# Grouped attention with its norm inside the pipeline and its mask added by VectorE; experts chosen sixteen samples at a time

## The chip, the core and the metric

The kernel runs on one core of a Trainium2 chip. Its time is the device time of one execution in microseconds (us). A core has TensorE (PE; its weight loads are listed apart as PEld), VectorE (DVE), ScalarE (ACT), GpSimd (POOL) and SyncE (SP), each with its own instruction stream; they wait for one another by semaphores. About 0.2% of this kernel's time is what a measurement can tell from no change.

## What is computed

64 samples of T = 113 tokens, D = 256 features, pass through: a patch projection and a state-space mixer, an attention over routed heads, a grouped attention, and a mixture of experts. Each of the last three is added to its input. The change touches the last two:

```python
def _layernorm(x): return (x - mean(x)) / sqrt(var(x) + 1e-5)       # over 256 features

# grouped attention: 16 query heads, 4 key heads, 64 wide
q, k, v = x @ Wq, x @ Wk, x @ Wv;  k, v repeated 4 times;  q, k = rope(q), rope(k)
att = einsum('bhtd,bhsd->bhts', q, k) / sqrt(64)
att = where(tril, att, -inf);  att = softmax(att);  y = (att @ v) @ Wo

# experts: 8 experts, 2 per token, 8 groups of 8 samples, capacity 128 in a group
probs = softmax(x @ w_router);  gate, idx = top_k(probs, 2)
priority = cumsum(one_hot(idx)) * one_hot(idx) - 1           # the slot in the expert
expert_out = gelu(dispatched @ wi) @ wo;  out = combine(expert_out, gate)
```

## The kernel before, in words

The program is a row of blocks; at each block's end all engines meet. The last three: the norm of the grouped attention, the grouped attention itself, the choice of experts; then the experts.

**Norm block** (`Norm`, helpers at L798 to L908). Sixteen quads of four samples: SP loads a quad (L78, L79), VectorE takes statistics (L62, L67), GpSimd the root (L844), VectorE normalises (L867), TensorE transposes (L888), ScalarE copies the result to `g_xnt`, which holds all 64 samples (L908).

**Attention block** (`grouped_attention`). `in_steps` writes every engine's stream as steps: in step i, each engine runs its list of stages, and a stage with lag n works on sample i-n. Streams are in order, so the list is the order. Eight steps are unrolled in a loop. SP first issues nine weight loads (L1384 to L1391); TensorE and VectorE wait for all of them. In step i TensorE does, in this order: every fourth step the keys of four samples (L1542, `wk`, lag 0), transposes of the weights of a head group (L1600, lag 7), then into the score banks `psc` the causal mask by four bf16 matmuls (L1582), which start the accumulation, and half of the scores on top (L1588, lag 5), transposes, a quarter of the queries of four samples (L1542, `wq`), the weighted values (L1610), transposes, the other half of the scores, transposes, the output projection (L1621, lag 8), the values (L1570, lag 6), and weighted values. VectorE: residual (L1528, lag 9), rope of keys (L1491 to L1494), softmax sum and reciprocal (L1518, L1522, lag 6), rope of queries, then the maximum of the scores (L1510) and their difference from it into `pr` (L1513), both read from `psc`. ScalarE: exponentials (L1463) between the copies of the transposes (L1470) and of the products (L1477). GpSimd: rotations (L1429 to L1438), the softmax division (L1447), and a copy of the current sample's columns (L1442).

TensorE's waits that matter: the next scores wait until the difference has left `psc` (`d_sh`); the first query part of four samples waits for the rope of keys (`d_km`); the output projection waits for the rope of queries of its step (`d_qm`), since both use the bank `px`.

**Choice of experts** (`choose`). Quads again: load, statistics (L62 to L70), root on GpSimd (L1771 to L1774), scaling on ScalarE (L1790), transposes and router logits on TensorE (L1826, L1836). After eight quads, `pick` on VectorE chooses for 32 samples in a chain of 56 small instructions (L1886 to L1932); then GpSimd sends each of the 32 samples to its two experts' places, two indirect DMAs a sample (L1675), with the roots of the second half between them. The second half is picked meanwhile, and its 32 samples are sent in the next block, beside the experts' matmuls.

Of the kernel before, what the change touches and what calls it, by code (L numbers as in the profile page):

```python
# [8 lines left out]
ALU = mybir.AluOpType  # L9
# [1261 lines left out]
KV = 4  # L1271
# [4 lines left out]
def grouped_phase(nc, io, idf, h_in, h_out, places):  # L1276

    with ExitStack() as ctx:
        m = Memory(nc, ctx, "g_")
        xnt = m.sb("xnt", [P, KD, SAMPLES * T])  # L1280
        with ExitStack() as inner:
            n = Memory(nc, inner, "gn_")
            pt = [n.ps(f"pt{b}", [P, KD, 512]) for b in (0, 1)]
            norm = Norm(n, xnt, pt)
            block = inner.enter_context(nc.Block())

            @block.sync
            def _(sp):
                norm.sync(sp, h_in)

            @block.gpsimd
            def _(pool):
                norm.gpsimd(pool)

            @block.scalar
            def _(act):
                norm.scalar(act)

            @block.tensor
            def _(pe):  # L1300
                norm.tensor(pe, idf)

            @block.vector
            def _(dve):
                norm.vector(dve)

        with ExitStack() as inner:
            grouped_attention(nc, Memory(nc, inner, "ga_"), inner, io, idf, xnt, h_in, h_out, places)


def grouped_attention(nc, m, ctx, io, idf, xnt, h_in, h_out, places):
    N, LEAD, UNROLL = SAMPLES, 16, 8
# [6 lines left out]
    idb = m.sb("idb", [P, P], BF16)  # L1319
    mask = m.sb("mask", [P, REP, T], BF16)  # L1320
# [4 lines left out]
    xcur = [m.sb(f"xcur{b}", [P, KD, T]) for b in (0, 1)]  # L1325
# [7 lines left out]
    h = [m.sb(f"h{b}", [P, D]) for b in range(UNROLL)]  # L1333
# [16 lines left out]
    g_x = m.sem("g_x")  # L1350
    t_v = m.sem("t_v")
    a_v = m.sem("a_v")
    t_sc = m.sem("t_sc")
    d_mx = m.sem("d_mx")
# [11 lines left out]
    loaded = [m.sem(f"loaded{b}") for b in range(UNROLL)]  # L1366
    stored = [m.sem(f"stored{b}") for b in range(UNROLL)]
    CORE, EXP, TURN, OUT, END = 5, 6, 7, 8, 9
    block = ctx.enter_context(nc.Block())
    scored = psc[0:T, :, 0:C].rearrange("p g (r t) -> p g r t", r=REP)  # L1370

# [9 lines left out]
    def _(sp):  # L1381
        for tile, name in ((wq[:].rearrange("p k r a c -> p k (r a c)"), "gwq"),
# [24 lines left out]
        for t in range(UNROLL):  # L1407
            sp.wait_ge(stored[t], 32 * (N // UNROLL))
# [826 lines left out]
```

## Time and profile before

| | us |
|---|---|
| median of 3 runs (4586.84 to 4593.23) | 4591.37 |
| the profiled execution | 4583.86 |
| its span, first to last instruction | 4582.1 |
| PE busy | 3674.0 (80%) |
| DVE busy | 2992.7 (65%) |
| POOL busy | 2418.8 (53%) |
| ACT busy | 1973.0 (43%) |

Busy shares are averages over blocks of different kind; what a block is worth is read from the timeline of that block. In the timeline, a row is one or several like instructions: start, duration, engine, line, what is written from what, and in brackets the idle time before with what ended it. The norm block begins at 2722 us, the attention block at 2782, the choice of experts at 3813, the experts at 3986.

### The profile page before, as it was taken

Reading aid. Unit: us, or ns where it says so; the run is one execution under the profiler, and the core shown is the slowest. Engines: PE = TensorE matmul, PEld = TensorE weight load, DVE = VectorE, ACT = ScalarE, POOL = GpSimd, SP = SyncE. Lnnn points to the kernel's source line nnn. Section 1 sums busy time; section 2 is a strip of 40 time slices with the busy share of each in tenths; the row PEclk is TensorE's granted clock in tenths of the full one; section 3 lists DMA queues with packets and bytes.
Section 4 is the critical chain, followed back from the end, with each engine's and each line's share of the span. In section 5 each row is a group of like instructions: output and inputs, shape, how many; then the busy total and the mean of one; then the engine's idle time right before and its main releaser. Section 6 shows DMA issues by size and latency. Waiting matters only on the chain. (4 is left out here: it accounts for less than half of the span.)

```text
span 4582.1 us, 58665 instructions
## 1 busy us (share of the span) xinstructions
PE 3674.0 (80%) x17806; PEld 2248.7 (49%) x17806; DVE 2992.7 (65%) x3876; ACT 1973.0 (43%) x3772; POOL 2418.8 (53%) x1778
## 2 busy tenths in 40 slices
PE   4788878877777888766788865999999995498990
PEld 2344434433333444335666653666666664366660
DVE  2988998989988899895566665666665655200112
ACT  4666666666666666641233331333333342221210
POOL 4777777777777777772222223444444432730225
PEclk8999999989989999996788876999999996599995
DMA  2000000000000000003011022000000002442656
GB/s 68 14 22 22 22 22 19 11 22 22 18 18 22 22 22 13 9 8 97 22 29 31 29 62 57 20 27 23 27 23 27 24 29 62 150 165 94 177 143 147
DMA packets 167141, 211.06 MB, mean 46 GB/s; under 512 B 15472, under 2 KB 151344, under 8 KB 166640
## 3 DMA queue, kind: packets, MB, share of 16 engines
q1 hardware_dynamic: 153424, 171.00, 12.3%
q0 software_dynamic: 12288, 33.57, 3.0%
q10 hardware_dynamic: 1184, 3.58, 0.2%
q8 instruction: 109, 1.79, 0.2%
q14 instruction: 136, 1.11, 0.1%
HBM read 137.52 MB, written 70.58 MB: 45 GB/s over the span
## 5 line engine op out<-in xcount | busy, mean ns | idle before, releaser
L340 POOL TENSOR_TENSOR m_dbu<-m_du,m_bs 128x904 f32<-128x904 f32 x512 | 1080.0, 2120 | 281.7 <-DVE m_hs L552 274.7
L552 DVE TENSOR_TENSOR_SCAN m_hs<-m_da,m_dbu 128x904 f32<-128x904 f32 x512 | 1041.8, 2035 | 78.6 <-ACT m_da L484 62.1
L674 PE MATMUL m_py<-m_hs,idf 128*128 128x452 f32 x2048 | 949.4, 589 | 1.2 <-DVE m_hs L565 1.2
L484 ACT ACTIVATE m_da<-m_delta,m_nega 128x448 f32<-128x448 f32 x1024 | 604.9, 627 | 206.2 <-DVE m_hs L552 195.3
L565 DVE TENSOR_TENSOR m_hs<-m_hs,m_pc 128x904 f32<-128x904 f32 x512 | 560.9, 1095 | 66.7 <-PE m_pc L665 51.8
L674 PEld LDWEIGHTS m_py<-m_hs,idf 128*128 128x128 f32 x2048 | 421.6, 207 | 261.8 <-issue 240.4
L1447 POOL TENSOR_TENSOR ga_pr<-ga_pr,ga_rec 113x1808 f32<-113x1808 f32 x64 | 205.5, 3211 | 558.2 <-DVE ga_rec L1522 558.2
L665 PE MATMUL m_pc<-m_bc,m_sel 96*128 96x452 bf16 x512 | 195.2, 381 | 264.5 <-DVE m_hs L565 264.4
L2100 DVE COPY ex_ans<-ex_pd 128x512 f32<-128x512 f32 x32 | 22.1, 692 | 461.0 <-PE ex_pd L2153 461.0
L1518 DVE TENSOR_REDUCE ga_tot<-ga_pr 113x16 f32<-113x1808 f32 x64 | 130.3, 2036 | 295.3 <-ACT ga_pr L1463 295.3
L1470 ACT ACTIVATE ga_prt<-ga_ptr 113x452 f32<-113x452 f32 x256 | 140.1, 547 | 328.4 <-PE ga_ptr L1600 324.3
L665 PEld LDWEIGHTS m_pc<-m_bc,m_sel 96*128 96x128 bf16 x512 | 50.3, 98 | 437.5 <-DVE m_hs L565 418.3
L473 ACT ACTIVATE m_bs<-m_pp 128x452 f32<-128x452 f32 x256 | 139.6, 545 | 239.9 <-PE m_pp L661 239.9
L1621 PE MATMUL ga_px<-ga_wo,ga_ot 128*113 128x256 f32 x1024 | 236.5, 384 | 0.6 <-ACT ga_ot L1477 0.6
L2142 PE MATMUL ex_pu<-ex_xt,e_wi 128*128 128x512 f32 x512 | 227.5, 603 | 2.3 <-ACT ex_xt L2083 2.3
L2153 PE MATMUL ex_pd<-e_wo,ex_hid 128*128 128x256 f32 x1024 | 225.0, 380 | 1.4 <-ACT ex_hid L2088 1.4
L630 PE MATMUL m_pp<-m_xnt,m_w 128*128 128x452 f32 x512 | 218.1, 548 | 5.8 <-ACT m_upad L405 2.9
L2088 ACT ACTIVATE ex_hid<-ex_pu 128x512 f32<-128x512 f32 x128 | 76.4, 597 | 337.1 <-PE ex_pu L2142 337.1
L1542 PE MATMUL ga_px<-g_xnt,ga_wq 128*128 (+1 forms) x512 | 211.6, 557 | 12.3 <-DVE ga_qm L1494 7.5
L661 PE MATMUL m_pp<-m_bc,m_sel 96*128 96x452 bf16 x256 | 103.7, 405 | 137.1 <-ACT m_bs L473 68.4
L1180 DVE TENSOR_SCALAR ra_wsel<-r_wqkv,r_picks 128x384 f32 x256 | 137.4, 537 | 108.8 <-issue 71.8
L2153 PEld LDWEIGHTS ex_pd<-e_wo,ex_hid 128*128 128x128 f32 x1024 | 193.2, 190 | 30.0 <-ACT ex_hid L2088 3.0
(264 smaller groups left out, 6805.1 us busy)
## 6 DMA issues: line engine op xcount, KB each, us to landing
e_wi<-in_ewi SPq DMA_DIRECT2D x16, 1024.0 KB, 5.1
e_wo<-in_ewo SPq DMA_DIRECT2D x16, 1024.0 KB, 7.7
m_patches<-in_patches SPq DMA_DIRECT2D x16, 768.0 KB, 5.8
places<-ga_zero SPq DMA_DIRECT2D x64, 128.0 KB, 1.7
ex_tok<-places SPq DMA_DIRECT2D x16, 512.0 KB, 8.8
answers<-ex_ans SPq DMA_DIRECT2D x16, 512.0 KB, 9.4
h<-m_fresh SPq DMA_DIRECT2D x16, 448.0 KB
m_h<-h SPq DMA_DIRECT2D x16, 448.0 KB
```

The lines of the kernel that those rows point to most:

```text
L340: pool.tensor_tensor(dbu[i % 4][:], du[b][:, 2 * jp:2 * jp + 2].rearrange("p j s t -> p j (s t)"), bs[:, n, :].unsqueeze(1).to_broadcast([ ...
L484: ins = act.activation(da[i % 2][:, j * C:(j + 1) * C].rearrange("p (s t) -> p s t", s=QUAD)[:, :, 1:T], delta[b][:, 2 * jp + j, :, 1:T], ...
L552: dve.tensor_tensor_scan(cell[:].rearrange("p j c -> p (j c)"), da[i % 2][:, 0:2 * C], dbu[i % 4][:].rearrange("p j c -> p (j c)"), 0.0, A ...
L565: dve.tensor_tensor(cell[:], cell[:], pc[:, 0:C].unsqueeze(1).to_broadcast([P, 2, C]), ALU.mult)\
L630: ins = pe.matmul(pp[:, 0:C], weight[:, k, j * P:(j + 1) * P], xnt[:, k, :], start=(k == 0), stop=(k == KD - 1))
L665: pe.matmul(pc[:, 0:C], sel[:, NS + i % NS, :], bc[b][:], start=True, stop=True).then_inc(t_c, 1)
L674: ins = pe.matmul(py[:, j, 0:C], idf[:, :], hs[i % 4][:, j, :], start=(n == 0), stop=(n == NS - 1))
L1447: pool.tensor_tensor(tile, tile, rec[0:T, :].unsqueeze(2).to_broadcast([T, KV * REP, T]), ALU.mult)\
L1542: ins = pe.matmul(px[:, a, 0:C], w[:, k, a, :], xnt[:, k, cols], start=(k == 0), stop=(k == KD - 1))
L1621: ins = pe.matmul(px[0:T, 1, 0:D], ot[t % 2][:, x, r, :], wo[:, x, r, :], start=(x == 0 and r == 0), stop=(x == 1 and r == REP - 1))
L2142: ins = pe.matmul(pu[f % 2][:], wi[b][:, k, f * P:(f + 1) * P], xt[b][:, k, :], start=(k == 0), stop=(k == KD - 1))
L2153: ins = pe.matmul(pd[r][:, g % 2, :], hid[b][:, f, g * P:(g + 1) * P], wo[b][:, f, :], start=(f == 0), stop=(f == FT - 1))
```

## The change

The norm block is gone. Its work is spread over the attention's steps as stages: SP loads a sample (lag 0), VectorE takes its statistics, GpSimd makes 1/sqrt and the shift by four small instructions (lag 1), ScalarE scales (lag 1), TensorE transposes into `ptr` and ScalarE copies to a ring of 16 samples (lag 2). All stages of the attention get 7 steps more lag (`BASE`), and 16 steps are unrolled. The values read the ring, so GpSimd's copy is gone. The weights are loaded from ScalarE's queue. The mask is no longer a matmul: VectorE adds it while it moves the scores out of `psc`, and the maximum and the difference read that result in SBUF. In `choose`, 32 samples become 16: four picks, two of them before or beside the first sends; roots of quads 8 to 15 stand after samples 0 to 3 and 11 to 14.

```diff
-    N, LEAD, UNROLL = SAMPLES, 16, 8
+    N, LEAD, UNROLL, TILES = SAMPLES, 16, 16, 8
+    STATS, ROOT, SCALE, XT, BASE = 0, 1, 1, 2, 7
     CORE, EXP, TURN, OUT, END = 5, 6, 7, 8, 9
+    XT_TO_TURN = BASE + TURN - XT
...
+        in_steps(sp, [(BASE + END + 4, store), (BASE + END + 4, clear), (0, load_norm), (BASE + CORE, load)], N, 2 * LEAD, UNROLL)
...
+        def root(s, t):
+            b = t % 4
+            pool.wait_ge(d_st, s * 2 + 2)
+            wait(pool, a_xn, s - 3)
+            pool.tensor_tensor(back[b][0:T, :], mv[b][0:T, 0:1], consts[0:T, 2:3], ALU.mult).then_inc(g_rstd, 1)
+            pool.tensor_tensor(rstd[b][0:T, :], mv[b][0:T, 1:2], consts[0:T, 0:1], ALU.add).then_inc(g_rstd, 1)
+            pool.wait_ge(g_rstd, s * 4 + 2)
+            pool.tensor_tensor(rstd[b][0:T, :], rstd[b][0:T, :], consts[0:T, 1:2], ALU.pow).then_inc(g_rstd, 1)
+            pool.wait_ge(g_rstd, s * 4 + 3)
+            pool.tensor_tensor(back[b][0:T, :], back[b][0:T, :], rstd[b][0:T, :], ALU.mult).then_inc(g_rstd, 1)
...
-        in_steps(pool, [(1, rotate_keys), (1, rotate_queries), (EXP, normal), (CORE, current)], N, LEAD, UNROLL)
+        in_steps(pool, [(BASE + 1, rotate_keys), (BASE + 1, rotate_queries), (BASE + EXP, normal),
+                        (ROOT, root)], N, LEAD, UNROLL)
...
+        def scaled(s, t):
+            act.wait_ge(g_rstd, s * 4 + 4)
+            wait(act, t_xt, s - 3)
+            act.activation(xn[t % 4][0:T, :], nh[t % TILES][0:T, :], ACT.Identity, scale=rstd[t % 4][0:T, 0:1],
+                           bias=back[t % 4][0:T, 0:1]).then_inc(a_xn, 1)
...
+        in_steps(act, [(BASE + TURN, turned(0)), (BASE + EXP, weigh(0)), (BASE + TURN, turned(1)),
+                       (BASE + EXP, weigh(1)), (XT, normal_turned), (BASE + TURN, turned(2)), (BASE + TURN, outs(0)),
+                       (BASE + TURN, turned(3)), (BASE + EXP, values), (BASE + TURN, outs(1)), (SCALE, scaled)],
...
+        def normalise(s, t):
+            dve.wait_ge(nloaded[t % TILES], rounds(s, t) + 32)
+            wait(dve, g_rstd, s * 4 - 12)
+            wait(dve, d_st, s * 2)
+            dve.bn_stats(stats[0:T, :], nh[t % TILES][0:T, :]).then_inc(d_st, 1)
...
+            dve.bn_aggr(mv[t % 4][0:T, :], stats[0:T, :]).then_inc(d_st, 1)
...
         def shift(s, t):
+            tile = pr[t % 4][0:T, :, :, :]
             dve.wait_ge(t_sc, s + 1)
-            dve.tensor_reduce(top[0:T, :, :], scored, AX_X, ALU.max).then_inc(d_mx, 1)
+            wait(dve, t_tr, (s - 3) * 4)
+            dve.tensor_tensor(tile, scored, mask[0:T, :].unsqueeze(1).unsqueeze(1).to_broadcast([T, KV, REP, T]), ALU.add)\
+                .then_inc(d_masked, 1)
+            dve.wait_ge(d_masked, s + 1)
+            dve.tensor_reduce(top[0:T, :, :], tile, AX_X, ALU.max).then_inc(d_mx, 1)
             dve.wait_ge(d_mx, s + 1)
-            wait(dve, t_tr, (s - 3) * 4)
-            dve.tensor_tensor(pr[t % 4][0:T, :, :, :], scored, top[0:T, :, :].unsqueeze(3).to_broadcast([T, KV, REP, T]),
+            dve.tensor_tensor(tile, tile, top[0:T, :, :].unsqueeze(3).to_broadcast([T, KV, REP, T]),
                               ALU.subtract).then_inc(d_sh, 1)
...
+        in_steps(dve, [(BASE + END, residual), (BASE, rope_keys), (BASE + EXP, inverse), (BASE, rope_queries),
+                       (BASE + CORE, shift), (STATS, normalise)], N, LEAD, UNROLL)
...
+        def turn_normal(s, t):
+            pe.wait_ge(a_xn, s + 1)
+            wait(pe, a_xt, s)
+            wait(pe, a_tr, (s - XT_TO_TURN) * 4 + 2)
+            for k in range(KD):
+                ins = pe.transpose(ptr[:, k * T:(k + 1) * T], xn[t % 4][0:T, k * P:(k + 1) * P], idf[0:T, 0:T])
+            ins.then_inc(t_xt, 1)
...
+            pe.wait_ge(a_xt, p + QUAD)
             bank_free(p)
             wait(pe, d_qm, p)
...
-                    wait(pe, d_sh, s)
-                    for g in range(KV):
-                        pe.matmul(psc[0:T, g, 0:C], idb[0:T, 0:T], mask[0:T, :, :].rearrange("p r t -> p (r t)"),
-                                  start=True, stop=False)
+                    wait(pe, d_masked, s)
...
-                                            turned_k[b][rows, a, x, :], start=False, stop=(r == REP - 1 and a == 1))
+                                            turned_k[b][rows, a, x, :], start=(a == 0), stop=(a == 1))
...
+    PARTS, PART_QUADS = 4, NQ // 4
+    S4, PG = S // PARTS, GROUPS // PARTS
...
+        AFTER_SAMPLE = {0: 8, 1: 9, 2: 10, 3: 11, 11: 12, 12: 13, 13: 14, 14: 15}
+        for q in range(2 * PART_QUADS):
             root(q)
-        pool.wait_ge(chosen, 1)
-        for s in range(S2):
+        for s in range(S // 2):
+            if s % S4 == 0:
+                pool.wait_ge(chosen, s // S4 + 1)
             send_sample(pool, x, put, places, sent, s)
-            if s % 2 and s // 2 < HALF_QUADS:
-                root(HALF_QUADS + s // 2)
+            if s in AFTER_SAMPLE:
+                root(AFTER_SAMPLE[s])
...
+        for q in range(NQ):
+            statistics(q)
+            pad(q)
...
+            if q >= PART_QUADS:
+                logits_out(q - PART_QUADS)
+                if q % PART_QUADS == PART_QUADS - 1:
+                    pick(q // PART_QUADS - 1)
+        for q in range(NQ - PART_QUADS, NQ):
+            logits_out(q)
+        pick(PARTS - 1)
```

TensorE, the attention's step 8 (a step with keys) before; `ga_ptr` holds transposes, `ga_psc` scores, `ga_px` projections, `ga_po` weighted values:

```order
L1542 MATMUL ga_px<-g_xnt,ga_wk 128x452 x4
L1600 MATMUL ga_ptr<-idf,ga_pr 113x113 x4
L1582 MATMUL ga_psc<-ga_mask,ga_idb 113x452 x4
L1588 MATMUL ga_psc<-ga_turned_k,ga_turned_q 113x113 x16
L1600 MATMUL ga_ptr<-idf,ga_pr 113x113 x4
L1542 MATMUL ga_px<-g_xnt,ga_wq 128x452 x4
L1610 MATMUL ga_po<-ga_prt,ga_v 64x452 x2
```

The same place on TensorE now:

```order
L1579 MATMUL ga_px<-ga_xnt,ga_wk 128x452 x4
L1639 MATMUL ga_ptr<-idf,ga_pr 113x113 x4
L1624 MATMUL ga_psc<-ga_turned_k,ga_turned_q 113x113 x16
L1639 MATMUL ga_ptr<-idf,ga_pr 113x113 x4
L1579 MATMUL ga_px<-ga_xnt,ga_wq 128x452 x4
L1572 MATMUL ga_ptr<-idf,ga_xn 128x113 x2
L1649 MATMUL ga_po<-ga_prt,ga_v 64x452 x2
```

The four mask matmuls in front of the scores are gone, and two transposes of the normalised sample stand behind the queries.

VectorE, from the score stage of one step into the next, now (`ga_pr` holds scores in SBUF, `ga_top` their maxima):

```order
L1538 TENSOR_TENSOR ga_pr<-ga_psc,ga_mask 113x1808
L1541 TENSOR_REDUCE ga_top<-ga_pr 113x16
L1543 TENSOR_TENSOR ga_pr<-ga_pr,ga_top 113x1808
L1505 BN_STATS ga_stats<-ga_nh 113x6
L1507 MEMSET ga_spare 1x1
L1508 BN_AGGR ga_mv<-ga_stats 113x2
L1548 TENSOR_REDUCE ga_tot<-ga_pr 113x16
```

Before, the reduction and the difference stood here alone; an addition is new ahead of them and the statistics behind them.

GpSimd in `choose`, the first sends before (`places` in DRAM gets the samples):

```order
L1675 DMA places<-e_x,e_put 24576x256 x4
L1771 TENSOR_TENSOR ec_shift<-ec_mv,ec_power 113x4
L1772 TENSOR_TENSOR ec_rstd<-ec_veps,ec_power 113x4
L1774 TENSOR_TENSOR ec_shift<-ec_shift,ec_rstd 113x4
L1675 DMA places<-e_x,e_put 24576x256 x4
```

and now, behind the root of quad 11:

```order
L1813 TENSOR_TENSOR ec_shift<-ec_shift,ec_rstd 113x4
L1715 DMA places<-e_x,e_put 24576x256 x16
L1810 TENSOR_TENSOR ec_shift<-ec_mv,ec_power 113x4
L1811 TENSOR_TENSOR ec_rstd<-ec_veps,ec_power 113x4
L1813 TENSOR_TENSOR ec_shift<-ec_shift,ec_rstd 113x4
L1715 DMA places<-e_x,e_put 24576x256 x2
```

The roots stand after single samples now; between quads 11 and 12 there are sixteen sends in a row.

## Rows read from the trace of the kernel before

**Rows 1.** Windows: us, busy us (count) of each engine, clock, DMA share, GB/s.
```profile
3300.00:3400.00 100.00, 100.00 (x796) 62.80 (x797) 59.13 (x64) 35.21 (x60) 38.80 (x28) 1.00 0.09 27
3870.00:3890.00 20.00, 1.35 (x4) 0.54 (x4) 18.08 (x67) 0.00 (x0) 1.48 (x2) 0.50 0.00 0
```
**Rows 2.** Timeline: first norm load, first weight load, first keys.
```profile
2722.33 0.34 SPq L78 DMA_DIRECT2D gn_nh<-h  x1
...
2782.56 0.42 SPq L1384 DMA_DIRECT2D ga_wq<-in_gwq  x1
...
2794.79 4.83 PE L1542 MATMUL ga_px<-g_xnt,ga_wk 128*128 128x452 f32 x8 [13.60 <-DMA ga_sin<-in_sin]
```
**Rows 3.** Timeline of TensorE, a step with keys and the next.
```profile
3301.26 3.30 PE L1542 MATMUL ga_px<-g_xnt,ga_wk 128*128 x8
...
3304.79 0.93 PE L1582 MATMUL ga_psc<-ga_mask,ga_idb 113*113 113x452 bf16 x4
...
3307.13 3.21 PE L1542 MATMUL ga_px<-g_xnt,ga_wq 128*128 x8
...
3318.69 0.65 PE L1600 MATMUL ga_ptr<-idf,ga_pr 113*113 113x113 f32 x4
3319.18 0.93 PE L1582 MATMUL ga_psc<-ga_mask,ga_idb 113*113 113x452 bf16 x4
3320.04 1.06 PE L1588 MATMUL ga_psc<-ga_turned_k,ga_turned_q 32*113 32x113 f32 x32
3321.03 0.65 PE L1600 MATMUL ga_ptr<-idf,ga_pr 113*113 113x113 f32 x4
...
3327.67 3.71 PE L1621 MATMUL ga_px<-ga_wo,ga_ot 128*113 128x256 f32 x16
```
**Rows 4.** Timeline of VectorE in the same step.
```profile
3323.14 2.04 DVE L1518 TENSOR_REDUCE ga_tot<-ga_pr 113x16 f32<-113x1808 f32 x1 [5.47 <-ACT ga_pr L1463]
...
3327.53 2.03 DVE L1510 TENSOR_REDUCE ga_top<-ga_psc 113x16 f32<-113x1808 f32 x1
```
**Rows 5.** Timeline of ScalarE in the same step, and its scaling in the choice.
```profile
3318.81 0.55 ACT L1477 ACTIVATE ga_ot<-ga_po 128x452 f32<-128x452 f32 x1 [0.54 <-PE ga_po L1610]
...
3319.91 0.95 ACT L1463 ACTIVATE ga_pr<-ga_pr 113x904 f32<-113x904 f32 x1
...
3827.30 4.04 ACT L1790 ACTIVATE e_x<-ec_h,ec_shift,ec_rstd 113x256 f32<-113x256 f32 x8 [21.08 <-POOL ec_shift L1774]
```
**Rows 6.** Timeline of GpSimd in the same step.
```profile
3325.54 3.21 POOL L1447 TENSOR_TENSOR ga_pr<-ga_pr,ga_rec 113x1808 f32<-113x1808 f32 x1 [6.45 <-DVE ga_rec L1522]
...
3329.03 1.15 POOL L1437 TENSOR_TENSOR ga_turned_q<-ga_qm 128x452 f32<-128x452 f32 x1
```
**Rows 7.** Timeline of the mixer, VectorE and GpSimd reading SBUF together.
```profile
209.17 4.18 POOL L340 TENSOR_TENSOR m_dbu<-m_du,m_bs 128x904 f32<-128x904 f32 x2
...
211.22 3.08 DVE L530 TENSOR_TENSOR m_lnw<-m_lnw,m_absz 128x904 f32<-128x904 f32 x1
...
214.34 1.10 DVE L532 TENSOR_TENSOR m_delta<-m_delta,m_lnw 128x904 f32<-128x904 f32 x1
```
**Rows 8.** Timeline of the choice of experts: second clear, router, first pick.
```profile
3818.62 3.47 DVE L1867 MEMSET e_x<- 32x4096 f32 x1 [0.80 <-issue]
...
3843.79 3.07 PE L1836 MATMUL ec_plg<-ec_wr,ec_xt 128*113 128x8 f32 x16
...
3848.26 3.07 PE L1836 MATMUL ec_plg<-ec_wr,ec_xt 128*113 128x8 f32 x16
...
3868.04 0.42 DVE L1886 TENSOR_REDUCE ec_small<-ec_logits 113x32 f32<-113x256 f32 x1
```
**Rows 9.** Timeline of GpSimd: first send, first root behind sends, last send.
```profile
3888.22 1.23 POOL L1675 DMA_INDIRECT places<-e_x,e_put  x1 [33.21 <-DVE ec_spare L1932]
...
3893.41 1.06 POOL L1772 TENSOR_TENSOR ec_rstd<-ec_veps,ec_power 113x4 f32<-113x4 f32 x1
...
3980.05 0.96 POOL L1675 DMA_INDIRECT places<-e_x,e_put  x1 [0.30 <-issue]
```

More of the change, by code:

```diff
@@ L1278, in grouped_phase, with grouped_attention @@
     with ExitStack() as ctx:
[L1279 to L1311, printed above, removed]
-    N, LEAD, UNROLL = SAMPLES, 16, 8
+        grouped_attention(nc, Memory(nc, ctx, "ga_"), ctx, io, idf, h_in, h_out, places)
+def grouped_attention(nc, m, ctx, io, idf, h_in, h_out, places):
+    N, LEAD, UNROLL, TILES = SAMPLES, 16, 16, 8
     wq = m.sb("wq", [P, KD, REP, 2, P])
@@ L1332, in grouped_attention @@
     rec = m.sb("rec", [P, KV * REP])
[L1333 removed]
+    h = [m.sb(f"h{b}", [P, D]) for b in range(TILES)]
     zero = m.sb("zero", [P, D])
@@ L1498, in rope_keys @@
                 return
+            if isinstance(p, int) and p == 0:
+                dve.wait_ge(weights, 144)
             wait(dve, t_k, per_quad(p, t) + 1)
@@ L1709, in choose @@
     sparef = m.sb("sparef", [P, 2, S])
-    small = m.sb("small", [P, 8, S2])
-    mask = [m.sb(f"mask{k}", HALF, BF16) for k in (0, 1)]
+    small = m.sb("small", [P, 8, S4])
+    mask = [m.sb(f"mask{k}", PART, BF16) for k in (0, 1)]
     upto = m.sb("upto", [P, T], BF16)
     every = m.sb("every", [P, T], BF16)
-    before = m.sb("before", [P, 2, HG, IN_GROUP + 1, E])
-    pos = m.sb("pos", HALF)
-    work = m.sb("work", HALF)
-    keep = m.sb("keep", [P, 2, S2])
-    row = m.sb("row", [P, 2, S2])
+    before = m.sb("before", [P, 2, PG, IN_GROUP + 1, E])
+    pos = m.sb("pos", PART)
+    work = m.sb("work", PART)
+    keep = m.sb("keep", [P, 2, S4])
+    row = m.sb("row", [P, 2, S4])
     pt = [m.ps(f"pt{b}", [P, KD, 512]) for b in (0, 1)]
     plg = [m.ps(f"plg{b}", [P, QUAD, E]) for b in (0, 1)]
-    pc = [m.ps(f"pc{k}", [P, 2, S2 * E]) for k in (0, 1)]
+    pc = [m.ps(f"pc{k}", [P, 2, S4 * E]) for k in (0, 1)]
     wr_in = m.sem("wr_in")
@@ L1800, in empty, with exponentials @@
             ins.then_inc(a_xt, 1)
-        def exponentials(half):
-            act.wait_ge(d, COUNT_SHIFTED + half * COUNT_HALF)
+        def exponentials(part):
+            act.wait_ge(d, shifted_count(part))
             act.activation(shifted[0:T, :, :], shifted[0:T, :, :], ACT.Exp).then_inc(a, 1)
-        for half in (0, 1):
-            quads = range(half * HALF_QUADS, (half + 1) * HALF_QUADS)
-            for q in quads:
-                scaled(q)
-                if q > quads[0]:
-                    empty(q - 1)
-            empty(quads[-1])
-            exponentials(half)
+        for q in range(NQ):
+            scaled(q)
+            if q:
+                empty(q - 1)
+            if q >= 7 and q % PART_QUADS == 3:
+                exponentials(q // PART_QUADS - 1)
+        empty(NQ - 1)
+        exponentials(PARTS - 1)
     @block.tensor
@@ L1851, in _ @@
                 pe.matmul(pc[k][0:T, 1, :], every[0:T, :], flat, start=True, stop=True).then_inc(t_c, 1)
+        for q in range(NQ):
+            turn(q)
+            if q:
+                route(q - 1)
+            if q >= 6 and q % PART_QUADS == 2:
+                ranks(q // PART_QUADS - 1)
+        route(NQ - 1)
+        ranks(PARTS - 1)
     @block.vector
```

234 lines of the change are left out of this document (117 added, 117 removed).

## The prediction

> **What bounds the kernel now.** I read the stretches around the two edited blocks first (windows by time), because the page's shares mix blocks. In the attention's steady part TensorE is busy 100 of 100 us at full granted clock and VectorE only 59 [rows 1]: there a microsecond off TensorE's row of instructions comes off the time, until VectorE's own loop takes over. In the last part of the first pick all engines but VectorE stand still, and TensorE's granted clock is 0.50, the 1.2 GHz level [rows 1]: there the chain of small VectorE instructions is the time. The timeline of the block borders comes next: the attention's keys start at 2794.8, 72.5 us after the norm block's first load at 2722.3, and what ended TensorE's last wait was the last weight load, first issued at 2782.6 [rows 2]. In the choice of experts, GpSimd sets the end: its first send is at 3888.2, where the wait for the pick ended, and its last at 3980.1 [rows 9].
>
> **Part 1, the head of the attention.** Removed are the norm block (60 us) and the 12.2 us from the first weight load to the keys [rows 2]. The weights are now issued at the block's start by ScalarE, so they can be in after the same 12.2 us, at 2734.5, or a little later since the sample loads share the DMA engines. ScalarE issues nine loads first, at 0.42 or somewhat more each [rows 2], some 5 us in all with its start; a sample must be loaded and its root made, 1.5 more. Then keys need five samples through scaling, transposes and copy, one after the other: 0.5 us (4.04 for eight, [rows 5]), two transposes and a copy of 0.55, with hand-overs some 1.8 us a sample. That is 2722.3 + 6.5 + 9 = 2737.8. I take 2738, so 57 us less; the bounds are the weights alone (61 less) and 2742 (53 less).
>
> **Part 2, the fill.** The first nine steps are limited by rope and scores handed to and fro between TensorE and VectorE. The score banks are now free after one VectorE pass of 2.05 us, not after two, which gives back about 1 us in each of three steps; the transposes lie in TensorE's waits. I take 3 less. The clock decides more: the same eight key matmuls take 4.83 us at a low grant and 3.30 later [rows 2, 3], so five such blocks could go either way by 1.5 each. Bounds: 8 less, 5 more.
>
> **Part 3, the steady steps.** A plain step is 14.39 us (between the two mask rows of [rows 3], less the keys, it is the same: with keys 3.04 more). Removed from TensorE's row: the mask, 3319.18 to 3320.04, 0.86. Added: two transposes, half of the four that take 3318.69 to 3319.18, so 0.25. Two waits then appear.
> ScalarE's scaling of 0.5 stands behind the copy that starts 0.12 into the step and takes 0.55, ahead of the first transposed copy; that one then ends at 0.12 + 0.55 + 0.5 + 0.55 = 1.72, and TensorE wants to overwrite the bank at 3321.03 - 3318.69 - 0.86 = 1.48 [rows 3, 5]. It waits 0.25. So a plain step becomes 14.39 - 0.86 + 0.25 + 0.25 = 14.03, 0.36 less.
> In a step with keys, the queries wait for the rope of the keys. The keys are done at 3.30 and the rope takes 2.2 (sum, reciprocal and rope are 4.39 between the VectorE rows of [rows 4], the sum 2.04 of it), so 5.5; TensorE stands there at 3307.13 - 3301.26 - 0.86 = 5.0 [rows 3]. The mask had covered this; 0.5 comes back, and such a step gains only 0.1.
> 56 steps are steady, 14 with keys: 42 x 0.36 + 14 x 0.1 = 16.5 less. In the last seven steps nothing is projected and no norm runs: 7 x 0.86 = 6 less. The seven before them have projections but no norm, which spares both 0.25: 3.5 less.
>
> Is VectorE's loop still covered? Its row gains one pass over 113x1808, unseen before in this form but beside two passes of the same size that take 2.03 (out of the score banks) and 2.04 (out of SBUF) [rows 4], and statistics of about 0.65: 12.2 us in a step of 14.03. The rope of queries ended 8.84 into the step (3327.53); with the mask gone and ScalarE 0.25 later it ends at about 8.25, while the output projection, which waits for it, stood at 8.98 and wants to start at 8.98 - 0.86 + 0.25 + 0.25 = 8.62. So 0.35 us is left. The difference then ends at 8.25 + 2.1 + 2.1 + 2.05 = 14.5, that is 0.5 into the next step; ScalarE's first exponential came at 3319.91 - 3318.69 = 1.22 and now comes 0.4 later [rows 5]. So 1.1 us is left on that side.
>
> What can use it up is the SBUF port. The difference now has both inputs in SBUF. In the mixer such a VectorE instruction took 3.08 where its like takes 1.10: it began at 211.22, and GpSimd's pair of SBUF reads ended at 213.35, just where 1.1 us of work remained [rows 7]. Here GpSimd divides for 3.21 from about 6.25, has four small root instructions (the power alone 1.06, [rows 9]; I take 1.4 together) and two rotations of 1.15 [rows 6], so it reads until 13.2. The difference wants to start at 12.45 and is held 0.75, less than the 1.1 that is free: no cost. The Trainium skill, page "SBUF — State Buffer", section "Who interferes with whom", says that a VectorE instruction with two SBUF inputs contends with a GpSimd instruction that reads SBUF, and that the later one waits for the whole of the other; by that rule the trace agrees in the mixer, and it speaks against this change, since the difference used to read PSUM.
> Bounds for the 56 steps: 34 less if neither 0.25 nor 0.5 appears, 10 more if port and hand-overs lengthen each step by 0.18 over before.
>
> **Part 4, the choice of experts.** The first pick needs four quads, not eight. The router's quads follow at 3848.26 - 3843.79 = 4.47 us [rows 8], so four are 17.9 less. The first scaling was at 3827.3 [rows 5]. VectorE cleared until 3822.1 [rows 8], cast four small tables, and only then took the statistics, while the first quad, requested at 3813.9, needs some 4 us; with clear and casts out of the way, statistics start near 3818 and not 3823.7. That is 6 us, by estimate, and TensorE keeps the distance. The pick starts at 3868.0 - 17.9 - 6 = 3844.1. From its start to the first send it took 20.2 [rows 8, 9]; 27 of its instructions go from 256 to 128 elements, each 0.42 before and, by the element rate of the passes above (2.04 us for 1808, 1.1 ns an element), 0.14 shorter, and the rest little: 15.8. The first send moves from 3888.2 to 3859.9, 28 less. The row of 64 sends and eight roots took 92.8 [rows 9] and stays so if no root or pick is late. The second pick should end near 3893, the sends of its samples begin at 3911; the last pick ends near 3950, the last send at 3953. So the block is 28 us shorter, with 31 and 20 as bounds, since the last margin is thin. The experts' block behind it is untouched.
>
> **Sum**, against the profiled execution's 4583.9: 57 + 3 + 16.5 + 6 + 3.5 + 28 = 114, so 4470. The median of the shown runs stands 7.5 above that execution; a median of new runs may lie anywhere between, and I take half of it: 4474.
>
> **Rivals.**
> A, the choice gives less: the four picks with their refills (statistics, roots, router at 1.2 GHz, a bank pair freed only by the previous logits copy) end last instead of the sends. For it: each pick now waits for a chain through four engines. Against: sends are 93 us and four picks 62. Only 10 of 28 is gained: 4492.
> B, the norm is not hidden but paced by ScalarE and VectorE, so that each of 56 steps is 1 us longer than I say, and the steady gain turns into 40 lost: 4530. For it: only 0.35 us is free in front of the output projection. Against: VectorE was 41% idle [rows 1].
> C, slower than before: the port. If GpSimd falls so far behind that the whole division of 3.21 lies in front of each difference, VectorE's loop (three passes 6.2, two exponentials 1.9, sum to rope 4.4 [rows 4, 5], hand-overs 0.3) goes from 12.8 to 16.0 us, 2.0 over my step, and 64 steps cost 126: 4474 + 126 = 4600. It decides once the difference is held more than 1.1 us, and makes the kernel slower than before when the step grows by more than 1.8. Against: the division starts 6 us ahead of the difference.
> D, no change of note: the saved norm block comes back as TensorE's time at the 1.2 GHz level in the fill. Nothing beyond the fill's 8 us speaks for it: about 4590.
>
> **How the numbers follow.** Forecast 0.79, A 0.10, B 0.06, C 0.03, D 0.02. Range: the terms' low ends together give 4583.9 - (61 + 8 + 34 + 6 + 3.5 + 31) = 4440, which would need all at once; I take 4450. Upwards A and the bad half of the fill and the steady steps lie under 4508. A measurement of this kernel can tell 0.2%, 9 us. Forecast, A and B are all faster by more than that: 0.95; D same 0.02; C slower 0.03.
>
> **What would show it.** Keys at about 16 us after the last store of the routed block. Plain steps of 14.0, output to output, those with keys 17.3 to 17.5, the second transposes waiting for ScalarE and the queries for the rope of keys. The difference at 2.04 or lengthened to about 2.8, without a wait of TensorE behind it. First send 46 us after the choice begins, not 75, and the sends without gaps. I am wrong if steps are over 14.4, if the output projection waits for the rope of queries, or if sends have gaps.

## The result: 59 us less, half of what was forecast

| kernel | median, us | lowest to highest | profiled execution / its span |
|---|---|---|---|
| before | 4592.3 | 4586.8 to 4595.9 (4 runs) | 4583.9 / 4582.1 |
| changed | 4533.3 | 4525.7 to 4539.7 (4 runs) | 4539.7 / 4538.0 |

The ratio is 0.9872 (95% interval 0.9853 to 0.989). The changed kernel is faster, by 59 us and not by 114 to 118; 4533.3 lies 25 us above the forecast range of 4450 to 4508.

Cut at the same landmarks, the two traces give this ledger. A block begins with its first load on SyncE and the experts begin with GpSimd's first memset.

| stretch | before | changed | difference | forecast |
|---|---|---|---|---|
| mixer and routed attention (code unchanged) | 2722.3 | 2737.1 | +14.7 | 0 |
| norm block or block start, to the first keys | 72.5 | 16.8 | -55.6 | -57 |
| first keys to first output projection | 94.6 | 95.6 | +1.0 | -3 |
| first to last output projection | 916.9 | 930.6 | +13.7 | -26 |
| last output projection to the choice | 7.2 | 7.5 | +0.3 | 0 |
| choice begins, to the first send | 74.8 | 53.5 | -21.3 | -28 |
| sends, to the start of the experts | 98.3 | 98.2 | -0.1 | 0 |
| experts (code unchanged) | 595.5 | 598.8 | +3.3 | 0 |

The first row is no part of the change. In the fourteen profiles of this case, of kernels whose code is the same up to that point, the attention's block began anywhere from 2707.6 to 2737.1 us: the profiled execution of the changed kernel is the latest of all and the slowest of its four. The edited stretches together say -62, close to the -59 of the medians. So the miss to explain sits in two rows: the steps of the attention (40 us short) and the choice of experts (7 short).

**The head came as forecast.** First the load on SyncE that begins the block, then the first keys, in TensorE's timeline (start, length, instruction, in brackets the idle time before it and what ended it). They answer [rows 2]: 16.8 us where 72.5 stood. What ended TensorE's last wait is again the last weight load, and not the samples' way through scaling and transposes: the fifth sample was transposed and copied 14.7 us into the block.

```profile
2737.06 0.33 SPq L78 DMA_DIRECT2D ga_nh<-h  x1
2753.89 5.87 PE L1579 MATMUL ga_px<-ga_xnt,ga_wk 128*128 128x452 f32 x8 [2.55 <-DMA ga_sin<-in_sin]
```

**The steps with keys did not.** From one output projection to the next a plain step now takes 13.75 us (14.39 before, forecast 14.03), which is better than forecast; the step after keys 14.1. But of thirteen steps with keys eight take 19.3 us, four 21.0 and the last one 18.6, where 17.4 stood and 17.3 to 17.5 was forecast, and two plain steps take 18.2. TensorE's timeline of the changed kernel, answering [rows 3]:

```profile
3324.89 3.62 PE L1660 MATMUL ga_px<-ga_wo,ga_ot 128*113 128x256 f32 x16
3329.31 0.98 PE L1649 MATMUL ga_po<-ga_prt,ga_v 113*64 113x452 f32 x4
3332.23 4.97 PE L1579 MATMUL ga_px<-ga_xnt,ga_wk 128*128 128x452 f32 x8 [1.94 <-DVE ga_h L1558]
```

The output projection ends at 3328.5 (16 matmuls), values and weighted values run to 3330.3, and then the keys' projection stands 1.94 us until VectorE has made `ga_h`, the residual. VectorE's timeline shows where the residual was:

```profile
3326.72 2.04 DVE L1541 TENSOR_REDUCE ga_top<-ga_pr 113x16 f32<-113x1808 f32 x1
3328.79 2.32 DVE L1543 TENSOR_TENSOR ga_pr<-ga_pr,ga_top 113x1808 f32<-113x1808 f32 x1
3331.03 0.41 DVE L1505 BATCH_NORM_STATS2 ga_stats<-ga_nh 113x6 f32<-113x256 f32 x1
3331.58 0.40 DVE L1558 TENSOR_TENSOR ga_h<-ga_h,ga_px 113x256 f32<-113x256 f32 x1
```

Its input was there from 3328.5 on. It stood behind the difference and the norm's statistics, because VectorE's list runs it first in the next step. The projection writes the two `px` banks and must not overwrite the one that the residual reads (`bank_free` waits for `d_h`). Below is the summary of waits of the changed kernel from 2750 to 3640 us (who waited, for whom, us in total, times, longest). It is every key step there, twelve waits of 1.94 to 1.98 us, and two waits of some 0.2 us of a queries' projection. The thirteenth key step, later and behind the last statistics, waits 1.13. Before, this wait was nowhere:

```profile
PE ga_px L1579 <- DVE ga_h L1558: 23.9, 14, 2.0
```

A second price comes on top: in four of those cases the eight matmuls behind the wait take 4.9 to 5.0 us and not 3.3. Windows (their length; busy us and count of PE, PEld, DVE, ACT, POOL; granted clock; DMA share; GB/s) over one long and one ordinary block of keys, both behind a wait of 1.9 to 2.0 us:

```profile
3332.20:3337.10 4.90, 4.87 (x9) 2.33 (x10) 0.00 (x0) 0.00 (x0) 0.00 (x0) 0.65 0.35 100
3271.30:3274.60 3.30, 3.29 (x10) 1.77 (x11) 0.00 (x0) 0.00 (x0) 0.00 (x0) 1.00 0.43 122
```

The granted clock is 0.65 on average over the first, so most of it ran at the level of 1.2 GHz, and 1.00, that is 2.4 GHz, over the second.

**Two steps stall.** The 18.2 us steps lie where the attention's loop, 16 steps long now and 8 before, jumps back. Rows of TensorE, ScalarE and VectorE from there:

```profile
3355.20 0.65 PE L1639 MATMUL ga_ptr<-idf,ga_pr 113*113 113x113 f32 x4 [2.10 <-ACT ga_prt L1484]
3354.61 0.55 ACT L1484 ACTIVATE ga_prt<-ga_ptr 113x452 f32<-113x452 f32 x1 [2.21 <-issue]
3355.52 0.42 DVE L1558 TENSOR_TENSOR ga_h<-ga_h,ga_px 113x256 f32<-113x256 f32 x1 [3.05 <-issue]
3356.07 4.99 PE L1579 MATMUL ga_px<-ga_xnt,ga_wq 128*128 128x452 f32 x8 [0.22 <-DVE ga_h L1558]
```

"issue" means that the engine waited for nothing that the profile shows. ScalarE and VectorE stand so for 2.2 and 3.05 us; TensorE waits 2.10 for ScalarE, and its next eight matmuls take 4.99 where they take 3.21 elsewhere [rows 3], at a granted clock of 0.67. The same kernel's DMA view, queue of instructions (packets, MB, share), in the windows 3352 to 3354 and 3354 to 3356: instructions are being fetched just then, four packets of this queue in 4 us. In the 930 us from the first output projection to the last it has 42.

```profile
q14 instruction: 2, 0.02, 3.3%
...
q14 instruction: 2, 0.02, 3.2%
```

Over the 63 intervals between output projections this sums up: 29 plain steps 18.8 us less, 11 behind keys 3.2 less, 13 with keys 30.2 more, two jumps 7.6 more, the last eight 2.2 less: 13.7 more.

**The choice.** The pick began 32.3 us after its block (forecast 30.7), but took 21.2 to the first send and not 15.8. Rows of SyncE, VectorE, ScalarE and GpSimd, answering [rows 8, 9]:

```profile
3787.50 0.42 SPq L1781 DMA_DIRECT2D ec_wr<-in_ewr  x1
3820.14 0.29 DVE L1931 TENSOR_TENSOR ec_shifted<-ec_logits,ec_small 113x128 f32<-113x128 f32 x1
3821.35 2.06 ACT L1831 ACTIVATE e_x<-ec_h,ec_shift,ec_rstd 113x256 f32<-113x256 f32 x4
3824.95 0.98 ACT L1840 ACTIVATE ec_xt<-ec_pt 128x452 f32<-128x452 f32 x2 [1.53 <-PE ec_pt L1867]
3825.82 0.31 ACT L1845 ACTIVATE ec_shifted<-ec_shifted 113x128 f32<-113x128 f32 x1
3826.23 0.29 DVE L1934 TENSOR_REDUCE ec_small<-ec_shifted 113x16 f32<-113x128 f32 x1 [5.80 <-ACT ec_shifted L1845]
3841.01 1.24 POOL L1715 DMA_INDIRECT places<-e_x,e_put  x1 [21.11 <-DVE ec_spare L1976]
3932.67 0.96 POOL L1715 DMA_INDIRECT places<-e_x,e_put  x1 [0.30 <-issue]
```

VectorE waits 5.8 us for an exponential of 0.31 us: ScalarE's list has a scaling and a copy, which itself waits for transposes, ahead of it. From first to last send it is 91.7 us, 91.8 before, so no root or later pick was late.

### The profile page after: what moved, and what is told of

Read it like the earlier page. It is cut to its first block and busy times, and to the rows that moved or that the text cites. A ratio compares the mean times of both kernels' runs of the same rounds, so it can differ in the third digit from the quotient of the medians.

```text
span 4538.0 us, 58968 instructions
## 1 busy us (share of the span) xinstructions
PE 3635.9 (80%) x17558; PEld 2225.0 (49%) x17558; DVE 3146.7 (69%) x4040; ACT 2003.6 (44%) x3870; POOL 2468.6 (54%) x1953
## 5 line engine op out<-in xcount | busy, mean ns | idle before, releaser
L1579 PE MATMUL ga_px<-ga_xnt,ga_wq 128*128 128x452 f32 x512 | 217.3, 569 | 19.7 <-DVE ga_km L1518 9.6
```

The lines of the kernel that those rows point to most:

```text
L1579: ins = pe.matmul(px[:, a, 0:C], w[:, k, a, :], xnt[:, k, cols], start=(k == 0), stop=(k == KD - 1))
```

## The experiments

All times are against the kernel before on the same chip. "Block" is the attention's block from its first load to the first load of the choice: 1091.1 us before, 1050.4 in the changed kernel. It is the better ruler for one edit, as it leaves out the unchanged stretches that vary by up to 30 us. It has a spread of its own: its last three intervals took 26.3 to 32.2 us over the fourteen profiles, and two profiles of one kernel (the one with all mends) gave 1006.1 and 1010.6.

### Each half alone

The second half of one kernel's text with the first half of the other (attention up to the expert phase, and the rest).

> The kernel before with the changed choice of experts alone. If the two parts add up, this saves what the changed kernel's trace shows between the start of the choice and its first send: 74.8 before, 53.5 after, so 21 us less (0.9954). The forecast had 28 (0.994). If the unchanged experts' block behind it gives part of it back (it was 3.3 us longer in the changed kernel), 18 us (0.996).

> The kernel before with the changed attention alone (norm in the pipeline, mask by VectorE, loop of 16 steps). By the changed kernel's trace the head saves 55.6 us, fill and steps give back 15 of them, so 41 us less (0.991). The forecast had 86 us less (0.981). If it comes out well over 41 less, the 14.7 us that the changed kernel's trace lost in the unchanged mixer and routed attention are no part of the change.

Choice alone: 0.9952 (0.9929 to 0.9975), by this 22 us less, first send 53.6 us after the choice begins, experts 596.7. Attention alone: 0.9898 (0.9873 to 0.9923), 47 us less, block 1052.3. The parts add up within their intervals, and the attention's has the same steps of 19.3, 21.0 and 18.2 us, so these are its own. Its block began at 2707.6, 29.5 us earlier than in the changed kernel's profile with the same code ahead: that settles the ledger's first row as a difference of executions.

### The residual ahead of the difference

```
-        in_steps(dve, [(BASE + END, residual), (BASE, rope_keys), (BASE + EXP, inverse), (BASE, rope_queries),
-                       (BASE + CORE, shift), (STATS, normalise)], N, LEAD, UNROLL)
+        in_steps(dve, [(BASE, rope_keys), (BASE + EXP, inverse), (BASE, rope_queries), (BASE + CORE, shift),
+                       (BASE + OUT, residual), (BASE + CORE, difference), (STATS, normalise)], N, LEAD, UNROLL)
```

(`shift` is split after the maximum; its last instruction is `difference`.)

> The changed kernel, with one move on VectorE: the residual (0.4 us) runs in the step of its output projection, between the maximum and the difference, and no longer in the next step behind the difference and the norm's statistics. Theory W: the keys' projection waits 1.95 us, 14 times, because the bank that it overwrites is read by a residual that stands behind the lengthened row of VectorE. Then key steps fall from 19.3 to about 17.4 us, the wait of the keys for the residual is gone, and some of the keys' blocks that took 4.97 us at a low clock take 3.3 again: 27 to 35 us less than the changed kernel, so about 0.980 of the kernel before. Rival S: TensorE stands there for the chain of softmax as well, which is 0.4 us later by this move; the wait only gets another name, key steps stay at 19 us and the ratio stays near 0.987.

Measured: 0.9762 (0.974 to 0.9784), 106 us less than before; the block is 1014.9, 35.5 shorter than the changed kernel's. The key steps are 17.34 us (the last 17.38) and the plain ones 13.75, also those behind keys; only the two at the jumps stay longer, 16.05 and 18.44. VectorE's rows of that kernel, the residual between its neighbours, and TensorE's keys of the same stretch, with no idle time ahead and at 3.30:

```profile
3306.02 2.04 DVE L1541 TENSOR_REDUCE ga_top<-ga_pr 113x16 f32<-113x1808 f32 x1
3308.02 0.42 DVE L1561 TENSOR_TENSOR ga_h<-ga_h,ga_px 113x256 f32<-113x256 f32 x1
3308.36 2.04 DVE L1546 TENSOR_TENSOR ga_pr<-ga_pr,ga_top 113x1808 f32<-113x1808 f32 x1
3292.28 3.30 PE L1582 MATMUL ga_px<-ga_xnt,ga_wk 128*128 128x452 f32 x8
```

The wait is gone and did not come back under another name, so theory W stands and S falls. The two medians lie further apart (106 and 59 us under the kernel before) than the 35.5 us of the blocks; the rest lies outside the block, where the code is unchanged.

### Norm alone, and mask alone

The changed kernel with the mask matmuls, `idb` and the wait for `d_sh` put back; and the kernel before with only `shift` and `scores` as in the changed one.

> The changed kernel with the mask put back on TensorE (four bf16 matmuls ahead of the scores, score banks held until the difference is made), so that of the attention's two edits only the norm as pipeline stages is left. Theory M: the wait of the keys for the residual comes from the third pass over the scores on VectorE. Then it is gone, plain steps are 13.75 + 0.86 = 14.6 us and key steps about 17.6, 61.4 in four steps against 60.9 in the changed kernel: the mask's move gained nothing in the steps (ratio 0.987 to 0.990). Rival N: the norm's statistics ahead of the residual are enough for the wait: key steps of 19 us and more, ratio 0.993.

> The kernel before with only the mask moved to VectorE; norm block, loop of 8 steps and choice of experts as before. Theory M: the third pass over the scores lets the residual come late. Without the norm's statistics (1 us on VectorE) the keys wait about 1 us and not 1.95 for it: key steps 18.2 us, plain steps 13.7; four steps 59.3 against 60.6 before, so with the last steps about 23 us less, ratio 0.995, the attention's block 1068 us long and not 1091. Rival: the wait needs both, statistics and third pass: key steps 17.3, 35 us less, ratio 0.9925.

Norm alone: 0.985 (0.9832 to 0.9867), block 1046.3, plain steps 14.44, key steps 17.49; the keys never wait for the residual. Rows of TensorE and VectorE of that kernel at a key step: maximum and difference end at 3313.4 although the statistics still stand ahead of the residual, which comes 0.6 us before the keys:

```profile
3309.16 2.04 DVE L1541 TENSOR_REDUCE ga_top<-ga_psc 113x16 f32<-113x1808 f32 x1
3311.33 2.04 DVE L1544 TENSOR_TENSOR ga_pr<-ga_psc,ga_top 113x1808 f32<-113x1808 f32 x1
3313.84 0.40 DVE L1559 TENSOR_TENSOR ga_h<-ga_h,ga_px 113x256 f32<-113x256 f32 x1
3314.83 3.30 PE L1580 MATMUL ga_px<-ga_xnt,ga_wk 128*128 128x452 f32 x8
```

So theory M holds: without the mask's third pass over the scores, 2.04 us, there is no wait, and N falls. The norm inside the pipeline costs a plain step 0.05 us and not the forecast 0.50: the two transposes take 0.29 of TensorE's row, about as much comes back in shorter neighbours, and neither the transposes' wait for ScalarE appeared nor a key step more than 0.06 us longer.

Mask alone: 0.9929 (0.9906 to 0.9952), block 1066.4, plain steps 13.5 to 13.6, key steps 18.4. The expected block of 1068 and key steps of 18.2 fit; the ratio was expected at 0.995, which is the end of the interval, and 0.9929 lies nearer to the rival's 0.9925. The rows decide between them: without statistics the keys still wait 1.1 us, where the rival has no wait.

```profile
3112.16 3.29 PE L1543 MATMUL ga_px<-g_xnt,ga_wk 128*128 x8 [1.13 <-DVE ga_h L1529]
```

The changed kernel's one key step without statistics waits the same 1.13. So the mask's move makes 1.1 of the 1.95, and the statistics of 0.55 with a difference that is 0.28 longer (next section) the other 0.8.

Read together: the norm's move brings 44.8 us of block by itself. The mask's move brings 24.7 us alone, but *added to the norm's* it brings nothing: the block is 4.1 longer (1046.3 to 1050.4; two more profiles with the same attention have 1051.9 and 1052.3). That it is a loss is not shown, as the ratios' intervals overlap. With the residual out of its way it brings 31.4 (1046.3 to 1014.9).

### The difference out of PSUM

```
-            dve.tensor_tensor(tile, scored, mask...)          # maximum and difference read tile
+            dve.tensor_tensor(scored, scored, mask...)        # maximum and difference read scored
...
-                    wait(pe, d_masked, s)
+                    wait(pe, d_sh, s)
```

> The changed kernel, but VectorE adds the mask in place in the score banks, so that maximum and difference read PSUM and no VectorE instruction of the softmax has two large SBUF inputs; TensorE's next scores wait for the difference. Theory P: the difference took 2.3 to 2.9 us and not 2.04 since GpSimd read SBUF beside it. Then it takes 2.04 in all 64 steps, and the residual behind it comes up to 0.8 us earlier: key steps 18.5 us; plain steps 13.8 to 13.9 since the scores now start where the difference ends. 5 to 10 us less than the changed kernel, ratio 0.985. Rival: the difference stays over 2.04 in those steps, so its inputs' place is not the cause, and plain steps grow: ratio 0.988 or more.

Measured: 0.986 (0.984 to 0.9879), block 1045.2. The difference takes 2.04 in all 64 steps (130.7 us); in the changed kernel 147.2, with 2.04 in 27 steps, 2.2 to 2.4 in 26 and 2.85 to 3.0 in eleven, all of them key steps. Theory P stands: two SBUF inputs beside GpSimd's reads lengthen it. Rows of the changed kernel, a key step, show how:

```profile
2976.39 1.15 POOL L1431 TENSOR_TENSOR ga_turned_q<-ga_qm 128x452 f32<-128x452 f32 x1
2976.57 2.87 DVE L1543 TENSOR_TENSOR ga_pr<-ga_pr,ga_top 113x1808 f32<-113x1808 f32 x1
2977.49 2.96 POOL L1432 TENSOR_TENSOR ga_turned_q<-ga_qm 128x452 f32<-128x452 f32 x1
```

The difference begins while a rotation has 0.97 us left, and ends 1.90 after that rotation's end. In every difference lengthened beside a rotation that distance is 1.90, with 0.30 to 1.09 us of the rotation left at the start. The next rotation, begun beside the difference, takes 2.96 where it takes 1.15 elsewhere [rows 6], and ends 1.0 after the difference; there are 13 such rotations, and none when the difference reads PSUM. The Trainium skill, page "SBUF — State Buffer", section "Who interferes with whom", says that of such a pair the second waits for the whole of the first; the trace agrees, for both engines. The second pays about what is left of the first; for VectorE that made 2.2 to 3.0 us out of 2.04. But the longest ones stand in the key step itself, not in front of the wait, so the keys' wait fell only by 0.27 us (rows of this run below), and key steps are 19.06 and not the 18.5 that I expected, two of them still 20.8.

```profile
3312.61 2.04 DVE L1543 TENSOR_TENSOR ga_pr<-ga_psc,ga_top 113x1808 f32<-113x1808 f32 x1
3315.77 3.27 PE L1579 MATMUL ga_px<-ga_xnt,ga_wk 128*128 128x452 f32 x8 [1.67 <-DVE ga_h L1558]
```

### The jump back

`UNROLL` 48 on the four compute engines (the ring of normed samples stays 16 wide); and 16 instead of 8 in the kernel before.

> The changed kernel, with the 48 steps of the attention's loop written out on TensorE, VectorE, ScalarE and GpSimd, so that no engine jumps back (the changed kernel jumps after 16 steps, the kernel before after 8). Theory J: the two steps of 18.2 us where 13.8 or 14.1 is usual are the two jumps back: VectorE, ScalarE and GpSimd stand for 2.2 to 3 us there with nothing to wait for. Both steps go, and 8 us with them (ratio about 0.985 of the kernel before), perhaps with shorter stalls in other places as the code is three times as long. Rival: the stalls come with the amount of instructions, not with the jump, and stay or grow: 0.987 or more.

> The kernel before with the attention's loop written out over 16 steps and not 8, nothing else (two jumps back, not five). Theory J: engines stand for some 2 to 3 us at a jump back over a body of 16 steps and not at one over 8, whatever the body does. Then two steps are 2 to 4 us longer than 14.4, and the attention's block is 1094 to 1099 us long. Rival: the stall belongs to the changed kernel's own body; then all steps stay at 14.4 and 17.4 and the block at 1091.

Written out: 0.9845 (0.9819 to 0.9871); no step of 18.2 is left, block 1038.7, so 11.7 less, 8.6 of it in these two steps. The ratio's interval overlaps the changed kernel's, so the whole time alone would not show it. A loop of 16 in the kernel before: 0.9999 (0.9987 to 1.0012), and no engine stands for a microsecond at its two jumps: they fall into key steps, which are 0.3 and 0.1 us longer than 17.44, as steps at the jumps of the loop of 8 are too (17.45 to 17.8 in two profiles). Its block is 1097.7, but 5.8 of the 6.6 us more lie in the last three intervals (12.1, 13.3, 6.7 for 10.6, 10.6, 5.2), and not at a jump; the granted clock is 0.77 over the last 30 us and was 1.00 in the kernel before. So theory J holds for the changed kernel and falls as I had put it: a jump over 16 steps is not enough. The kernel with the norm alone, also a loop of 16, narrows it: VectorE stands 2.9 us and ScalarE 2.0 at its jumps too, though its steps there are only 1.4 longer (15.85 and 15.93). So the norm's stages in the body bring the stall, without the mask's move. They are more instructions on VectorE, ScalarE and GpSimd; that it is their number is likely and not shown. The Trainium skill, page "Runtime: NRT & Kernel Launch", section "Instruction fetch mechanics", says that a taken branch to a target outside the window of code that is held makes the engine wait for a fetch by DMA; the four transfers of the instruction queue during the stall agree, and the loop of 16 in the kernel before has two on that queue at each jump, without a stall. From what size of body on it happens here was not tried.

### The exponentials ahead of the newest quad

```
         for q in range(NQ):
+            if q >= 7 and q % PART_QUADS == 3:
+                exponentials(q // PART_QUADS - 1)
             scaled(q)
             if q:
                 empty(q - 1)
-            if q >= 7 and q % PART_QUADS == 3:
-                exponentials(q // PART_QUADS - 1)
```

> The changed kernel; in the choice of experts ScalarE takes the exponentials of a pick ahead of the scaling of the newest quad, not behind it and a copy. Theory Q: the first pick took 21.2 us and not the forecast 15.8 because VectorE waits 5.8 us for exponentials queued behind 4 us of scaling and a copy. Then that wait is about 1 us and the first send comes about 48.7 us after the choice begins, not 53.5. Rival: the exponential function itself must be made ready on ScalarE and that is the 5.8 us; then nothing moves. The time of the whole kernel can't tell 5 us in one look; the rows of the pick do.

In one profiled execution the first send comes at 50.6 us, 2.9 earlier; 48.7 was expected. VectorE's waits for the exponential and for the ranks in that kernel:

```profile
3809.71 0.28 DVE L1934 TENSOR_REDUCE ec_small<-ec_shifted 113x16 f32<-113x128 f32 x1 [1.36 <-ACT ec_shifted L1845]
3816.12 1.60 DVE L1954 TENSOR_TENSOR ec_before<-ec_before,ec_pc 113x16 f32<-113x16 f32 x8 [1.53 <-PE ec_pc L1886]
```

The wait shrinks from 5.80 to 1.36, so theory Q holds, but 1.53 comes back as a wait for TensorE's rank matmuls, which stand behind transposes and routing of the newest quad.

### All mends together

> The changed kernel with three mends: the residual between maximum and difference, the loop's 48 steps written out, exponentials ahead of the newest quad's scaling. If they add up: the 0.9762 of the first, less 7 us for the two jumps back (steps of 16.1 and 18.4 that are left there), less 5 us for the exponentials: 0.9736. If code of three times the length costs something once the waits are gone: 0.976 or more.

> The changed kernel with the residual between maximum and difference and the exponentials ahead of the newest quad's scaling, the loop left at 16 steps. By the traces so far: attention's block 1015 us, first send 50.6 us after the choice begins. Beside the kernel with all three mends on the same chip it tells what writing the loop out is worth: about 9 us by the two blocks' lengths, nothing by the two ratios so far (0.9762 and 0.9763). Ratio expected 0.9755.

> The kernel with all three mends once more, next to the one without the written-out loop. If the block's length counts, it is about 9 us (0.2%) shorter than that one: 0.9735 to 0.974. If the longer code costs the same elsewhere, there is no difference, and blocks outside the attention must be longer in its trace.

All three: 0.9763 (0.9744 to 0.9782), where 0.9736 was expected, and 0.9771 (0.9751 to 0.9792) the second time; residual and exponentials only, loop of 16: 0.9762 (0.974 to 0.9784), median 4476.4. Writing the loop out gains nothing measurable. The expectation for that case, that other blocks must then be longer, doesn't hold either: the experts take 597.6 us in both of the last two. Blocks are 1006.1, 1010.6 and 1009.8. The two jumps (15.9 and 17.5 in place of 13.75, 5.9 us) are saved, but each key step is 17.51 and not 17.34, 2.2 us in thirteen; what makes them longer is open. The rest is mostly the last steps, which took 12.2, 13.3 and 6.6 us in the second profile of the written-out kernel and 10.6, 10.6 and 5.2 in the first. The version to keep is the changed kernel with the residual and the exponentials moved and its loop as it is: 2.4% under the kernel before, where the change alone is 1.3%.

## Why the prediction was wrong

- **Part 1, head: the size right, in part by luck.** 55.6 us for 57. The five samples took 14.7 us and not 15.7, but the weights, forecast in at 12.2 or a little later, were in only at 16.8 and ended the wait.
- **Part 2, fill: small miss.** 1.0 more for 3 less, within its bounds of 8 less and 5 more.
- **Part 3, steady steps: wrong, and this is most of the miss.** The step that failed is the check of VectorE's row. The prediction worked out that the difference ends at 14.5, "that is 0.5 into the next step", asked only whether ScalarE's exponential was late by that, and concluded that 1.1 us was free. Behind the difference on the same engine stand the statistics and the residual, and the first instruction of TensorE's next step, in one step of four, waits for the residual. Its own numbers, 0.5 for the difference and about 0.65 for the statistics, with the residual's row of 0.4, and TensorE wanting the banks at 0, give a wait of 1.55. It measured 1.95 in twelve key steps and 1.13 in the thirteenth, and with the clock that fell behind four of them the key steps cost 30 us more instead of 1.4 less. In a plain step nothing shows it, as there the first user of the banks is the queries' projection, 2.1 us later.
- **The costs that were counted in Part 3 were too high.** The transposes' wait for ScalarE (0.25) does not appear, and plain steps are 13.75, not 14.03. The queries' wait for the rope of the keys was forecast at 0.5 and measured at 0.36, in one step 0.56.
- **The last steps: too much.** 6 us less was forecast for the steps without projection. The first five intervals without it gave 3.9, but the last three came out 1.7 longer, in a stretch that varies by 5.9 us between profiles.
- **The jump back of the longer loop: not considered.** 7.6 us. That the loop goes from 8 to 16 steps was in the diff; that 16 steps alone do not stall took a run to show.
- **Part 4, choice: right mechanism, mis-sized.** 21.3 for 28. The pick's 27 smaller instructions did get shorter (0.29 for 0.42); without the wait for the exponential the pick took 15.4 us of the forecast 15.8. That wait was 0.55 us in the kernel before, since all quads behind the first pick's had already left ScalarE, as its row there shows:

```profile
3869.47 0.42 DVE L1890 TENSOR_REDUCE ec_small<-ec_shifted 113x32 f32<-113x256 f32 x1 [0.55 <-ACT ec_shifted L1804]
```

Now the pick begins with quads in flight, and the exponential queues behind their scaling and copy: 5.80. The prediction shortened the instructions of the row and kept its one wait. The sends themselves came as forecast.
- **Rivals.** B had nearly the right number, 4530, by luck, for another reason: no step is 1 us longer, plain ones are shorter. The port of C is real, and the prediction's account of it held (the difference lengthened to about 2.8, measured 2.87): 16.5 us over 64 instructions of VectorE, but only what of it stands ahead of the keys' wait (0.27 us a key step) reached the time. A and D did not happen.
- **The range** took the steady steps' bad bound as 10 us more; it measured 13.7 more by the ledger, and A's share and the fill's bad half were not enough to cover it together.

## What to carry to other kernels

When an engine's row gets longer, follow every instruction that stands behind the lengthened one on that engine up to the first that another engine waits for, also across the border of a step, and test it against the rarest step kind and not the common one. When two edits lean on the same slack, run each alone: here the second edit gained 24.7 us alone and nothing on top of the first, until a 0.4 us instruction was moved. Where a single wait is taken for the sum of its instructions, look up in the trace how much of it is idle and for whom.

## What the runs showed of the hardware

- Code that is the same up to that point reached it between 2707.6 and 2737.1 us in fourteen profiles; compare blocks, not spans, when an edit is worth less than that. The last three intervals of the attention took 26.3 to 32.2 us, with a granted clock over the last 30 us of 1.00 in a short and 0.77 in a long case.
- A stop of TensorE of 1.95 us was followed by a granted clock of 0.65 over the next 4.9 us in one case and of 1.00 in another, with the same instructions on either side; of twelve such stops in the changed kernel four had eight matmuls of 4.9 to 5.0 us behind them and eight had 3.3; where the stop was gone, all these blocks ran at 3.3 us.
- At a jump back in a loop VectorE stood 2.95 to 3.05 us and ScalarE 2.1 to 2.2 with one body; with a body of as many steps without the norm's stages the steps there were at most 0.3 us longer.
- A VectorE subtraction over 113x1808 takes 2.04 us in all 64 cases with its large input in PSUM. With both inputs in SBUF, and begun beside a GpSimd rotation, it ends 1.90 us after the rotation does, and takes up to 3.0; a rotation begun beside it takes 2.96 and not 1.15.
